# Probability-times-value blocks in pairs at the even steps of a fused transformer block

## The edit

The transposition keeps its place. The block of step s-3 is no longer issued at every program step: at even program steps the blocks of steps s-4 and s-3 are issued one after the other, and at odd ones none. The hand-written last group starts with one block more, the one left over. The other engines' programs are untouched.

```diff
--- before.py
+++ after.py
@@ -788,10 +788,14 @@
                         spread_tops(2)
                     if g or s > 1:
                         between[s]()
-                    for act_on, back in ((turn, 2), (attend, 3)):
+                    at = steps_of(g, p, s, 2)
+                    if is_group(at[0]):
+                        turn(*at)
+
+                    for back in (4, 3) if s % 2 == 0 else ():
                         at = steps_of(g, p, s, back)
                         if is_group(at[0]):
-                            act_on(*at)
+                            attend(*at)
 
             def last(g):
 
@@ -799,7 +803,7 @@
 
                     return steps_of(g, g % 2, s, 0)
 
-                scores(*at(0)), attend(*at(-3)), values(g, 0), turn(*at(-2)), scores(*at(1)), latent_v_turn(g)
+                scores(*at(0)), attend(*at(-4)), attend(*at(-3)), values(g, 0), turn(*at(-2)), scores(*at(1)), latent_v_turn(g)
```

## The computation

```python
x = x + attention(layernorm(x))     # x: (8, 2048, 512)
x = x + ffn(layernorm(x))

# attention: 16 heads of 32, a sliding window of 128 keys in blocks of 128 queries
scores = jnp.einsum('bhnqd,bhnkd->bhnqk', qb, kb) * scale
scores = jnp.where(allowed, scores, NEG)
attn = jax.nn.softmax(scores, axis=-1)
local = jnp.einsum('bhnqk,bhnkd->bhnqd', attn, vb)
# and 64 latent tokens (means of 32 tokens each), 4 heads: remote
gate = jax.nn.sigmoid(local @ gl_w + remote_h @ gr_w)
mixed = gate * local + (1.0 - gate) * remote_h
return mixed @ out_w + out_b
# ffn: x @ w_int4 + bias + (x @ a) @ b
```

## The kernel as it stood

| | before |
|---|---|
| time, median of 3 (lowest, highest) | 480.48 us (479.3, 528.63) |
| the profiled execution, slowest core | 493.0 us |
| cores of the profiled execution | 488.2 to 493.0 us, granted TensorE clock 0.894 to 0.917 |
| TensorE (PE) busy | 433.7 us, 88% |
| VectorE (DVE) busy | 413.7 us, 84% |
| ScalarE (ACT) busy | 323.2 us, 66% |
| GpSimd (POOL) busy | 307.5 us, 62% |
| chain that ended last | PE 51%, DVE 16%, POOL 12% |

### One profiled run, no edit

The page is one execution under the profiler, slowest core; times in us unless marked ns, Lnnn a source line. Parts: engine busy times, 40 slices in busy tenths (PEclk is TensorE's granted clock), DMA queues, the critical chain, the costliest instruction groups (busy, mean ns, idle before and its releaser), DMA issues.

```text
span 493.0 us, 12042 instructions; the slowest of 8 cores (488.2 to 493.0 us)
## 1 busy us (share of the span) xinstructions
PE 433.7 (88%) x4410; PEld 294.9 (60%) x4410; DVE 413.7 (84%) x898; ACT 323.2 (66%) x950; POOL 307.5 (62%) x285
## 2 busy tenths in 40 slices
PE   0286787689989999999999999999999999989776
PEld 0254474467755886478755885688568855645332
DVE  5578779999998889597877999999999888989661
ACT  0485179878964696457945797579757975787411
POOL 5236414547884677364981788478847882866881
PEclk9998698888888888888888999999999999989998
DMA  7792412330223021310224022601230223000201
GB/s 219 240 175 77 96 43 60 71 86 2 60 55 103 2 49 44 116 52 1 66 55 140 1 47 47 164 4 41 57 123 1 49 56 113 1 3 1 86 22 64
DMA packets 23290, 33.20 MB, mean 67 GB/s; under 512 B 7296, under 2 KB 8320, under 8 KB 23232
## 3 DMA queue, kind: packets, MB, share of 16 engines
q1 hardware_dynamic: 21024, 32.26, 24.3%
q10 hardware_dynamic: 2208, 0.17, 0.3%
HBM read 15.64 MB, written 4.19 MB: 40 GB/s over the span
## 4 chain that ended last, share of the span: by engine, by line
PE 51%; DVE 16%; POOL 12%; issue 8%; SPq 7%; ACT 4%; DMA 1%; DVEq 0%; POOLq 0%; ACTq 0%
PE wide L506 32%; PE ps_loc L552 5%; PE ps_pt L537 4%; PE ps_prev L520 3%; DVE negm L1411 2%; PE wide L561 2%; DVE prob L1408 2%; POOL prob L1179 2%; POOL msum L1120 2%; PE ps_own L528 2%; POOL qk_s L1108 2%; SPq L423 2%; DVE prob_t L1426 2%; POOL stage L1123 2%; ACT prob L849 1%
## 5 line engine op out<-in xcount | busy, mean ns | idle before, releaser
L849 ACT ACTIVATE prob<-prob,ebias,scales 128x128 f32<-128x128 f32 x256 | 123.0, 489 | 11.0 <-DVE ebias L1413 10.8
L1179 POOL TENSOR_TENSOR prob<-prob,pinv 128x512 f32<-128x512 f32 x64 | 66.8, 1044 | 97.2 <-DVE pinv L1418 96.9
L506 PE MATMUL wide<-xT,wqk 128*128 128x256 f16 x768 | 96.4, 287 | 0.0
L506 PEld LDWEIGHTS wide<-xT,wqk 128*128 128x128 f16 x768 | 78.1, 103 | 14.0 <-DVE wqk L384 1.5
L843 ACT ACTIVATE prob<-ps_prev 128x512 f32<-128x512 f32 x60 | 35.6, 593 | 68.1 <-PE ps_prev L523 67.8
L1108 POOL TENSOR_TENSOR qk_s<-qk_f,qk_s 128x512 f16<-128x512 f32 x32 | 39.5, 1233 | 38.0 <-DVE qk_s L1500 38.0
L1425 DVE TENSOR_TENSOR prob_t<-ps_pt,prev_t 128x512 f32<-128x512 f32 x64 | 42.9, 671 | 13.7 <-PE ps_pt L537 13.5
L1408 DVE COPY_PREDICATED prob<-own_mask,ps_own 128x512 f32<-128x512 int32 x64 | 46.7, 730 | 6.4 <-ACT prob L843 4.2
L506 PE MATMUL wide<-wv,xT 128*128 128x512 f16 x192 | 50.5, 420 | 0.0
L849 ACT ACTIVATION_READ_ACCUMULATOR prob<-prob,ebias,scales 128x1 f32 x256 | 50.2, 196 | 0.0
L506 PE MATMUL wide<-wffn,yT 128*128 128x512 f16 x192 | 48.7, 409 | 0.1
(11 more groups left out here) (235 smaller groups left out, 923.8 us busy)
## 6 DMA issues: line engine op xcount, KB each, us to landing
q_st<-qk_s SPq DMA_DIRECT2D x96, 64.0 KB, 2.0
k_st<-qk_s SPq DMA_DIRECT2D x96, 64.0 KB, 2.0
xin<-L_attn_x SPq DMA_DIRECT2D x8, 512.0 KB, 4.1
stage<-L_attn_x SPq DMA_DIRECT2D x8, 512.0 KB, 4.1
y<-stage SPq DMA_DIRECT2D x16, 256.0 KB, 2.3
stage<-L_attn_qkv_w SPq DMA_DIRECT2D x4, 512.0 KB, 11.4
vals<-L_attn_qkv_w SPq DMA_DIRECT2D x1, 1024.0 KB, 13.0
prob_t<-L_attn_rkv_w SPq DMA_DIRECT2D x1, 512.0 KB, 13.7
```

Source lines behind the costliest of these rows:

```text
L506: mm = pe.matmul(outp, lhs(a, k), rhs(b, k), start=(t == 0), stop=(t == len(terms) - 1))
L849: ins = act.activation(prob[:, slot(g, s), h, :], prob[:, slot(g, s), h, :], ACT.Exp, scale=s_exp, bias=ebias[:, s % 2, h:h + 1], accum_ou ...
L1179: pool.tensor_tensor(prob[:, slot(g, s)], prob[:, slot(g, s)], pinv[:, s % 2].unsqueeze(2).to_broadcast([P, HQ, P]), ALU.mult).then_inc(no ...
```

## Expected

The prediction took TensorE to bound the kernel where the change acts. From 480.5 us it took 1 us for block entries and added 0.5 us for the vector engine's delay: 480.0 us, range 476.5 to 484.0.

## On the chip

Run time went up by 0.92%.

The changed kernel is slower by 0.9%: the ratio to the kernel before, run beside it, is 1.0092 with a 95% interval of 1.0066 to 1.0118. The medians of 12 executions each are 485.19 us after and 481.48 us before. The ratios leave out the executions that a lowered clock on some cores made longer, so they differ a little from the quotients of the medians. The profiled execution of before ran partly at a granted clock of 0.81, and that of after did not, so their spans (493.0 and 480.4 us) and busy sums aren't compared; steady groups are compared where both had a granted clock of 1.00.

The account below looks back on a forecast made before the run.

Parts of the forecast that it names:

- TensorE bounds the kernel where the change acts: Between 222 and 262 us the chain of waits never leaves TensorE; a pair's two blocks still take 1.34 us.
- The weight loads' idle time: At entry into TensorE's blocks, 0.19 us each idle; saving 0 to 0.05 us for each of 32, about 1 us.
- The vector engine's copy waits for the older block of the pair: At even steps the masked copy waits 0.67 us later than before; nearly all of this should be absorbed.
- The delay given back to the end: What the vector engine's later copy at even steps returns to the kernel's end: an estimated 0 to 1 us.
- The strongest way to the other side: The 0.67 us delay unabsorbed in all 32 even steps costs 21 us, giving 502 us; chance of over 2% slower 0.04.
- It moves each odd-numbered block one program step later: In TensorE's order, two blocks follow one transposition at even steps, none at odd; no instruction added or reshaped.

## Looking back

### Why the prediction was wrong

The forecast was 480.0 us, range 476.5 to 484.0, half a microsecond less than before. Measured were 485.19 us and a ratio of 1.0092.

The main cause is TensorE's granted clock. Once a group TensorE waits for the vector engine ahead of the latent output product. This wait grew from 0.74 to 1.85 us. Behind it the granted clock fell in 20 of 32 cases, and the next product took 4.44 instead of 2.75 us. The three cores with three or four falls were the slowest of the profiled execution, 480.1 to 480.4 us, and those with one or two took 475.6 to 477.1 us. With the wait filled by unused products, down to 0.54 us, no fall was left, and the ratio to the kernel before was 1.0036 instead of 1.0092: about 2.7 of the 4.4 us lost (1.2 to 4.2 by the two intervals), or more, are the clock, since the added products have a price of their own.

The wait grew for two reasons. TensorE had less to do, an estimated 0.8 us a group (four pairs at about 0.21 us). And the period of a group, which a loop through TensorE and the vector engine sets, grew from 48.91 to about 49.3 us, because at program step 6 two blocks now stand between the transposition and the scores and output projection that the vector engine awaits. With the pair at step 6 taken apart and the three others kept, the wait was 1.17 us, no clock fell, and the ratio was 0.9972. With a pair at step 6 alone the wait was 1.44 us, no clock fell either, and the ratio was 1.0048.

The Trainium skill, "TensorE: Matmul & The Clock Gate", section "What's actually happening", says that a clock gate is set by how busy TensorE has been recently. By that rule a longer wait can cost more than itself, and the traces agree in 20 of 32 cases (mean granted clock 0.62 behind 1.84 us idle, 1.00 behind 0.74 us).

Point by point:

- "TensorE bounds the kernel where the change acts": this step failed first. It rested on a stretch of the trace, 222 to 262 us, in which TensorE had no idle time, but there the granted clock was 0.81. Where it was 1.00, TensorE already waited 0.74 us a group for the vector engine. At the lower clock TensorE's work had hidden the loop.
- The weight loads' idle time, 0.19 us for each block, was priced at a saving of 0 to 0.05 us each. The saving was mis-sized and it was real: two blocks apart take TensorE 2 x 1.10 us with their transpositions, up to the next scores, and a pair takes 1.55 us plus 0.44 us for the step without one (352.83 - 352.39), so 0.21 us less. But in the steady groups it lies off the path: it turned into idle time ahead of the latent output product. With three pairs a group, none at step 6, the kernel gained 0.28%.
- The vector engine's copy waits for the older block of the pair, by up to 0.67 us, and this is nearly absorbed: right in the steady groups. It waited 0.35 us, and with that wait alone the period grew by 0.09 us, since the wait for the projection shrank from 0.62 to 0.29 us.
- The delay given back to the end was put at 0 to 1 us, counting only this wait: this step failed too. What was missed is the other effect of the same move: the second block also delays everything behind it in TensorE's order, 0.45 us for the scores and the projection, at the one step of eight whose end the vector engine awaits. The sum of two blocks over two steps stays nearly the same; the work in front of the awaited product does not.
- "The strongest way to the other side" had the right direction, a delay passed round through the engines, but it named the copy's wait in all 32 even steps, 21 us. The loop passes through one step of each group, and the larger part of the loss, the granted clock, was not in the prediction: a term left at nothing that came to about 2.7 us or more.
- "It moves each odd-numbered block one program step later" has the wrong blocks. The block of an odd step stays where it was, and that of the even step before it moves from the odd program step to the next even one. No term of the sum hangs on it.

What stays open: the vector engine's later wait alone cost 1.5 us in the whole, of which the steady groups show at most about 0.4 us (0.09 in each of four). A run without the later wait in the last group suggests that the rest arose there. The pair at step 6 alone cost 2.3 us, of which the four periods from the first to the fifth latent output product of the steady stretch show 1.1 (195.92 against 194.85 us). Outside these periods the granted clock falls in the kernel before too, near 100, 140 and from 415 us on, and what the change does there was not separated. And why the clock fell behind 20 waits and not behind 12 others of the same length isn't shown.

### What to carry to other kernels

Moving work between steps of a software pipeline leaves an engine's sum alone but changes what stands in front of each product that another engine awaits. Find the product that the other engine waits for last, and batch small blocks only where they don't stand in front of it: here three pairs of four gained 0.28%, and the fourth alone lost 0.48%. Look at the granted clock of the stretch before calling an engine the bound. And look at where TensorE's saved time gathers: here it went into one wait a group, behind which the clock fell.

### What the runs showed of the hardware

- In steady groups, with one such wait in each, TensorE's granted clock fell behind 20 of 32 waits of 1.83 to 1.99 us, and behind none of the 32 waits of 0.81 to 0.98 us, 32 of 1.17 to 1.33 us and 32 of 1.40 to 1.65 us in three other kernels. At a mean of 0.62, between the levels of 1.2 and 2.4 GHz, twelve 128x512 f16 matmuls took 4.44 us instead of 2.75.
- Adding twelve unused 128x256 f16 matmuls in each group to the changed kernel (24 took 2.79 us where 12 take 1.48) cut the wait from 1.85 to 0.54 us, left no fall of the clock behind it, and lowered the ratio to the kernel before from 1.0092 to 1.0036.
- Two 16-matmul blocks of 32 columns back to back took 1.08 us where one took 0.64 to 0.65 us.
